# Where the moments, router scores and ranks of a batch are made

**Trace summary.** One profiled execution on the slowest core, in us unless ns is written; L12 is line 12 of the kernel. 1 busy time (PEld: TensorE's weight loads), 2 busy tenths in 40 slices (PEclk: granted clock), 3 DMA queues, 4 the chain that ended last, 5 costly groups with the idle time before them and its releaser, 6 DMA issues. The chain is left out here.

```text
span 2102.1 us, 29724 instructions
## 1 busy us (share of the span) xinstructions
PE 1637.4 (78%) x10510; PEld 935.8 (45%) x10510; DVE 1336.3 (64%) x2869; ACT 1393.0 (66%) x1258; POOL 272.9 (13%) x356
## 2 busy tenths in 40 slices
PE   4549698896978979788766378988889588998883
PEld 4323243332433334243321257776667435565552
DVE  1747558575574755658321457777775389999975
ACT  0079999999999999999998233333332265666520
POOL 0103223132221313223111100000000000000000
PEclk9889999999999999999998779898999688888886
DMA  3300000000000000000000200000000000000100
GB/s 115 127 1 1 1 1 1 2 1 2 1 1 2 1 2 1 2 2 1 1 1 0 78 1 8 9 8 8 8 8 1 20 1 20 20 20 20 40 21 21
DMA packets 30851, 30.49 MB, mean 15 GB/s; under 512 B 2628, under 2 KB 29936, under 8 KB 30704
## 3 DMA queue, kind: packets, MB, share of 16 engines
q1 hardware_dynamic: 30704, 28.57, 4.4%
HBM read 20.08 MB, written 8.49 MB: 14 GB/s over the span
## 5 line engine op out<-in xcount | busy, mean ns | idle before, releaser
L387 ACT ACTIVATE a_TP<-SC 128x2048 f32<-128x2048 f32 x288 | 571.6, 1985 | 117.4 <-PE SC L493 117.3
L393 ACT ACTIVATE a_TP<-a_TP 128x2048 f32<-128x2048 f32 x288 | 583.0, 2025 | 0.0
L515 PE MATMUL OB<-a_TP,a_VA 128*17 128x512 f32 (+3 forms) x3072 | 323.5, 518 | 4.2 <-POOL a_TP L362 4.2
L493 PE MATMUL SC<-a_QT,a_KT 64*128 64x512 f16 (+3 forms) x1536 | 183.4, 340 | 176.3 <-ACT a_TP L387 174.4
L362 POOL TENSOR_SCALAR_AFFINE_SELECT a_TP<-a_TP 128x512 f32<-128x512 f32 x256 | 190.3, 762 | 714.8 <-ACT a_TP L393 714.8
L493 PEld LDWEIGHTS SC<-a_QT,a_KT 64*128 64x128 f16 x1536 | 53.1, 96 | 400.7 <-ACT a_TP L387 373.2
L444 PE MATMUL AUX<-a_WQKV,a_HT 128*128 128x512 f32 x256 | 127.4, 625 | 4.9 <-DVE a_VR L681 3.8
L515 PEld LDWEIGHTS OB<-a_TP,a_VA 128*17 128x17 f32 x3072 | 62.1, 98 | 137.6 <-issue 107.0
L712 DVE COPY a_OS<-OB 128x512 f32<-128x512 f32 x64 | 43.9, 687 | 124.5 <-PE OB L515 123.6
L687 DVE COPY a_KT<-AUX 128x1024 f16<-128x1024 f16 x64 | 44.3, 692 | 107.2 <-PE AUX L459 107.2
L459 PE MATMUL AUX<-ident,a_QKS 128*128 128x128 f16 x1024 | 70.9, 224 | 13.0 <-DVE a_VR L681 12.8
(11 more groups left out here) (309 smaller groups left out, 3102.5 us busy)
## 6 DMA issues: line engine op xcount, KB each, us to landing
X<-in_L_attn_x_dram SPq DMA_DIRECT2D x8, 1024.0 KB, 5.3
out_dram<-t_EKV SPq DMA_DIRECT2D x8, 1024.0 KB, 4.4
wmod<-in_L_wmod_dram SPq DMA_DIRECT2D x2, 1536.0 KB, 8.2
r_ROWS<-mod_dram SPq DMA_DIRECT2D x8, 384.0 KB, 6.6
r_N<-in_L_ffn_W_dram SPq DMA_DIRECT2D x2, 640.0 KB
r_NQ<-in_L_ffn_W_qkv_dram SPq DMA_DIRECT2D x1, 768.0 KB
r_N<-in_L_ffn_W_dram SPq DMA_DIRECT2D x1, 682.0 KB
a_Z<-in_L_attn_w_q_dram SPq DMA_DIRECT2D x1, 256.0 KB, 2.9
```

The source lines that it names most:

```text
L387: nc.scalar.activation(TP[:, u % NTP], SC[:], ACT.Tanh, scale=1.0 / (50.0 * DK ** 0.5 * SPLIT_SCALE ** 2)).then_inc(s_th, 1)
L393: nc.scalar.activation(t, t, ACT.Exp, scale=50.0).then_inc(s_ex, 1)
L493: last = nc.tensor.matmul(SC[:, j, at:at + n], KT[rows, pair, i * P:(i + 1) * P], QT[rows, pair, n0:n0 + n], start=True, stop=True)
L515: last = nc.tensor.matmul(OB[m % 2][32 * j:32 * j + DK + 1, to:to + n], VA[:, i, 4 * q + j, :], TP[:, u % NTP, j, at:at + n], start=(i == ...
```

**Old kernel.**

- median of 3 runs: 2103.35 us (2099.89 to 2110.06)
- profiled execution, its own time: 2103.94 us
- its span: 2102.1 us
- mean granted TensorE clock: 0.896 of full speed
- busy: TensorE / VectorE / ScalarE / GpSimd: 78% / 64% / 66% / 13%
- attention's last write to X starts: 1165.06 us
- routed block's first row load / first tanh of its MLP: 1194.78 us / 1278.9 us

**Task.**

```python
h = _layernorm(x) * (1 + ca) + sa
x = x + ga * _L0_attn_ref(h, ...)          # 16 heads, softcap, causal, 1024 x 1024
h = _layernorm(x) * (1 + cb) + sb
x = x + gb * _L0_ffn_ref(h, ...)           # routed block
...                                         # L1: time mixing, experts

def _L0_ffn_ref(x, w_router, W_qkv, W_out, g1, g2, W1, W2, W3):
    scores = x @ w_router
    _, idx = jax.lax.top_k(scores, CAP)     # CAP = 128
    x_sel = jnp.take_along_axis(x, idx[:, :, None], axis=1)
    ...                                     # attention and gated MLP on the 128 selected rows
    return x.at[jnp.arange(Bq)[:, None], idx].set(x_proc)
```

**Patch.** In attention, VectorE makes the moments of the batch before (steps `RANK_STEPS` of units 9 to 16), its router scores from X less its mean, and, in units 30 to 35, the ranks themselves, by comparisons that count with `accum_out`; TensorE spreads the scores over rows (`score_rows`, units 26 to 29). Kept in SBUF are RANK, RSTD and NMR, a column for each tile of 128 tokens. The eighth batch has no attention after it: its moments, scores and ranks are made once in the routed block, in the first pass of `staggered` (`once`). The routed block loses its statistics, router, comparison and counting steps; the one-hot matrix is one comparison of a counting row with the rank columns, is used for the gather as it is, and is transposed for the scatter. The gate rows of all batches (GR) are loaded once at its start, ROWS holds two rows instead of three, and its next load waits for `selected` and `row` instead of `delta`. All step orders in the three `staggered` calls are new. The removed functions are in the listing above and left out here.

```diff
...
+    for n in range(4):
+        put(26 + n, ("score_rows", n))
+    RANK_STEPS = {9: ("stats0",), 10: ("stats1",), 11: ("moments",), 12: ("root",), 14: ("wrow", (0, 3)), 15: ((3, 6),),
+                  16: ((6, 8), "scaled"), 30: ("clear", 0), 31: (1,), 32: (2,), 33: (3,), 34: (4, 5), 35: (6, 7, "sum")}
+    RANK_LINKS = 3 + RSQRT_LINKS + 1 + 3 + 1 + NT + 1
...
+        SCR = LV
+        CNT = STATS[:].rearrange("p i c -> p (i c)")[:, 0:3 * NT].rearrange("p (k i) -> p k i", k=3)
+        VRF = VR[:].rearrange("p i c -> p (i c)")
+        WROW, WR, PRODUCT = VRF[:, 0:D], VRF[:, D:2 * D], VRF[:, 2 * D:4 * D].bitcast(BF16)
+        QKF = QKA[:].rearrange("p m i c -> p (m i c)")
+        SROW, JUNK = QKF[:, 0:T], QKF[:, T:2 * T].bitcast(BF16)
+        LOW = st.enter_context(nc.sbuf_tensor("a_LOW", [P, P], BF16))
...
+                with sp.Fori(1, B) as b:
+                    sp.wait_ge(s_va1, b + 1)
+                    sp.dma_start(WROW.rearrange("p (h c) -> p h c", h=2),
+                                 g["mod_dram"][0, 2 * CB:2 * CB + 2, bass.ds(b - 1, 1), :].rearrange(
+                                     "v b c -> b v c").to_broadcast([P, 2, P])).then_inc(s_wr, 16)
+                    sp.dma_start(WR, w_router.unsqueeze(0).to_broadcast([P, D])).then_inc(s_wr, 16)
...
+                    elif stage == "score_rows":
+                        pe.wait_ge(s_scr, b + 1)
+                        for t in range(2):
+                            last = nc.tensor.matmul(aux[:, t * P:(t + 1) * P],
+                                                    SCR[:, 2 * n + t:2 * n + t + 1].to_broadcast([P, P]), ident[:],
+                                                    start=True, stop=True)
...
+                    elif stage == "score_rows":
+                        last = nc.vector.tensor_copy(SROW[:, n * D:(n + 1) * D], aux[:, 0:D])
...
+                def rank(b, what, link):
+                    rb = b - 1
+                    rows = RANK[:, bass.ds(rb * NT, NT)]
+                    if what in ("stats0", "stats1"):
+                        if what == "stats0":
+                            wait_apart(dve, s_auxf, uses("project_out", 3, rb)[0])
+                        for i in range(4 * int(what[-1]), 4 * int(what[-1]) + 4):
+                            last = nc.vector.bn_stats(STATS[:, i, :], X[:, rb * NT + i, :])
+                        if what == "stats1":
+                            last.then_inc(c_rank, 1)
+                            link.k += 1
+                    elif what == "moments":
+                        wait_apart(dve, c_rank, link.before + link.k)
+                        for i in range(NT):
+                            last = nc.vector.bn_aggr(MV[:, i, :], STATS[:, i, :])
+                        link(last)
+                        link(nc.vector.tensor_scalar(LV[:], MV[:, :, 1], 1e-5, None, ALU.add))
+                    elif what == "root":
+                        rsqrt(dve, nc, link, LV[:], LR[:], LT[:])
+                        nc.vector.tensor_copy(g["RSTD"][:, bass.ds(rb * NT, NT)], LR[:])
+                        nc.vector.scalar_tensor_tensor(out=g["NMR"][:, bass.ds(rb * NT, NT)], in0=MV[:, :, 0], scalar=-1.0,
+                                                       in1=LR[:], op0=ALU.mult, op1=ALU.mult)
+                    elif what == "wrow":
+                        wait_apart(dve, s_wr, 32 * b)
+                        link(nc.vector.tensor_tensor(WROW, WROW, WR, ALU.mult))
+                    elif isinstance(what, tuple):
+                        for i in range(*what):
+                            k = i - what[0]
+                            last = nc.vector.scalar_tensor_tensor(out=PRODUCT[:, k * D:(k + 1) * D], in0=X[:, rb * NT + i, :],
+                                                                  scalar=MV[:, i, 0:1], in1=WROW, op0=ALU.subtract, op1=ALU.mult,
+                                                                  accum_out=SCR[:, i:i + 1])
+                        link(last)
+                    elif what == "scaled":
+                        nc.vector.tensor_tensor(SCR[:], SCR[:], LR[:], ALU.mult).then_inc(s_scr, 1)
+                    elif what == "clear":
+                        dve.wait_ge(s_low, 2)
+                        wait_apart(dve, s_auxf, uses("score_rows", 3, b)[0])
+                        wait_apart(dve, s_scr, b + 1)
+                        link(nc.vector.memset(CNT[:], 0.0))
+                    elif what == "sum":
+                        link(nc.vector.tensor_tensor(CNT[:, 0], CNT[:, 0], CNT[:, 1], ALU.add))
+                        nc.vector.tensor_tensor(rows, CNT[:, 0], CNT[:, 2], ALU.add)
+                        link.done()
+                    else:
+                        i, sc = what, SCR[:, what:what + 1]
+                        if i:
+                            nc.vector.tensor_scalar(JUNK[:, 0:i * P], SROW[:, 0:i * P], sc, 0.0, ALU.is_ge, ALU.add,
+                                                    accum_out=CNT[:, 0, i:i + 1])
+                        nc.vector.tensor_scalar(JUNK[:, i * P:T], SROW[:, i * P:], sc, 0.0, ALU.is_gt, ALU.add,
+                                                accum_out=CNT[:, 1, i:i + 1])
+                        last = nc.vector.scalar_tensor_tensor(out=JUNK[:, T:T + P], in0=SROW[:, i * P:(i + 1) * P], scalar=sc,
+                                                              in1=LOW[:], op0=ALU.is_equal, op1=ALU.mult,
+                                                              accum_out=CNT[:, 2, i:i + 1])
+                        link(last)
...
+                        if first and u == 16:
+                            nc.vector.memset(SCR[:], 0.0).then_inc(s_scr, 1)
+                        if not first:
+                            for what in RANK_STEPS.get(u, ()):
+                                if what == "stats0":
+                                    ranks = Linker(dve, c_rank, b - 1, RANK_LINKS)
+                                rank(b, what, ranks)
...
+            elif which == 3 and first:
+                step(1, B - 1)
...
+                rows(0, 0)
+                sp.dma_start(WROW.rearrange("p (h c) -> p h c", h=2),
+                             rows_dram[0, 2 * CB:2 * CB + 2, B - 1:B, :].rearrange("v b c -> b v c").to_broadcast(
+                                 [P, 2, P])).then_inc(s["router_row"], 16)
+                for b in range(B):
+                    sp.dma_start(GR[:, b, :].rearrange("p (h c) -> p h c", h=2),
+                                 rows_dram[0, 2 * GB:2 * GB + 2, b:b + 1, :].rearrange("v b c -> b v c").to_broadcast(
+                                     [P, 2, P])).then_inc(s["gates"], 16)
+                rows(1, 1)
                 with sp.Fori(1, B // 2) as j:
                     for n in range(2):
-                        sp.wait_ge(s["delta"], 2 * j + n - 1)
+                        sp.wait_ge(s["selected"], 2 * j + n - 1)
+                        sp.wait_ge(s["row"], 2 * j + n - 1)
                         rows(n, 2 * j + n)
...
+                def score_rows7(n, b):
+                    pe.wait_ge(s["scores7"], 1)
                     for i in range(NT):
...
+                        last = nc.tensor.matmul(BK[1][2 + i // 4][:, (i % 4) * P:(i % 4 + 1) * P],
+                                                SCR[:, i:i + 1].to_broadcast([P, P]), ident[:], start=True, stop=True)
+                    last.then_inc(s["score_rows7"], 1)
...
                 def one_hot_t(n, b):
                     pe.wait_ge(s["one_hot"], b + 1)
+                    wait_apart(pe, s["added"], 4 * b + 2)
                     for i in range(NT):
-                        last = nc.tensor.transpose(BK[n][i // 4][:, (i % 4) * P:(i % 4 + 1) * P], PT[n][:, i, :], ident[:])
+                        last = nc.tensor.transpose(BK[n][i // 4][:, (i % 4) * P:(i % 4 + 1) * P], PM[n][:, i, :], ident[:])
                     last.then_inc(s["one_hotT"], 1)
                 def gather(n, b):
-                    pe.wait_ge(s["one_hotT_out"], b + 1)
+                    pe.wait_ge(s["one_hot"], b + 1)
+                    wait_apart(pe, s["z"], 2 * b + 2)
+                    wait_apart(pe, s["added"], 4 * b + 3)
...
+                staggered(pe, [(0.028, gather), (0.151, one_hot_t), (0.171, transpose2(U, "u1T", "u1", 3, 0)), (0.372, qkv), (0.491, scores(0)),
+                               (0.568, scores(1)), (0.622, scores(2)), (0.831, exp_transposed(0)), (0.909,
+                               exp_transposed(1))],
+                              [(0.005, scores(3)), (0.02, exp_transposed(2)), (0.053, exp_transposed(3)), (0.154, heads), (0.27, transpose2(U,
+                               "headsT", "heads_out", 1, 0)), (0.363, attended), (0.384, transpose2(U, "u2T", "u2",
+                               1, D)), (0.391, hidden), (0.589, processed), (0.772, scattered(0)), (0.774,
+                               scattered(1)), (0.89, scattered(2)), (0.941, scattered(3))],
```

(103 more changed lines are left out.)

159 lines of the change are left out of this document (48 added, 111 removed).

**Effect.** Change in run time: -3.0%.

The changed kernel takes 2041.89 us (median of 4 runs, 2036.89 to 2046.70) against 2104.70 us (4 runs, 2099.89 to 2110.06): a ratio of 0.9701, 95% interval 0.9663 to 0.9738. The profiled execution took 2038.38 us, its span 2036.0 us, 66.1 us under that of before.

| stage | before, us | after, us | gain |
|---|---|---|---|
| start to attention's first tanh | 119.0 | 116.3 | 2.7 |
| that tanh to attention's last write to X | 1046.1 | 1061.6 | -15.6 |
| to the routed block's first row load | 29.7 | 31.1 | -1.3 |
| to its first MLP tanh | 84.1 | 82.8 | 1.3 |
| seven batches on, to its last MLP tanh | 364.0 | 280.8 | 83.2 |

A forecast was written before the change was run, and what follows sets the result against it. TensorE and its hand-overs with VectorE were taken to set the routed block's pace. Gains of 91 us there and 7 at its start, less 6 in attention, about 92 us, gave 2,011 us, 80% range 1,975 to 2,058.

The forecast's parts named there:

- TensorE's work and the hand-overs with VectorE set the pace: Routed block: TensorE, filling 44 to 45 of 50 us, and its hand-overs with VectorE set the 52.0 us batch pace.
- 10 us of TensorE and 19 us of VectorE go: Routed block, per batch: score-row products and counting matmuls leave TensorE; statistics, router products, comparisons and root chain leave VectorE.
- about 39 us remain: Routed block: expected pace near 39 us a batch, seven intervals of 13 us giving 91 us gained.
- About 35 us of work and 4 of idle time: Routed block: about 35 us of TensorE work left a batch, plus the idle time such a chain keeps.
- 16 us of ScalarE: Routed block: ScalarE's share of a 50 us stretch before the change, as the prediction read it.
- The row wait shrinks: Routed block: the wait for reloaded rows, 25.9 us in all, shrinks with gates resident and loads not awaiting a batch's end.
- The routed block's start is 5 to 10 us earlier: First batch needs no ranks of its own, against the last batch's moments, scores and comparisons and ten row loads.
- Attention loses 6 us: Attention takes on about 25 us of VectorE and 2 us of TensorE work a batch; most fits, 6 us charged.
- the lag that was foreseen: Attention: where norm steps leave VectorE no gaps, its lag can reach the score matmuls; 6 us charged.
- 91 + 7 - 6: Gain in us: 91 from the routed block's pace, 7 from its earlier start, less 6 in attention; about 92.

**Why the prediction held its direction but not its sum.**

It foresaw 92 us of gain, 2,011 us; measured were 62.8 us by the medians and 66.1 by the spans. The time is inside the range of 1,975 to 2,058 us. Main cause: the routed block's pace fell from 52.0 to 40.1 us a batch (83.2 us in seven intervals), and this took two things at once, the rank steps leaving the block, VectorE's above all, and a new order of steps, with a shorter way to the gather, that fills the time. With the old work of both engines put back into the new order the pace was 50.8 us; with the work left out of the old order it was 49.3 us, and 48.1 us with the rows loaded early there too.

- *TensorE's work and the hand-overs with VectorE set the pace; 10 us of TensorE and 19 us of VectorE go, so about 39 us remain.* The pace came out near that, at 40.1 us, but by luck in part. About 35 us of work and 4 of idle time were foreseen; in the five middle intervals TensorE was busy 37.6 us and idle 2.0. The 35 us was 45 less 10, and 45 us is TensorE's share of 50 us, not of a 52 us batch. 8.9 us of TensorE and 16.8 us of VectorE went. (Its 16 us of ScalarE holds for one of the two stretches read, 16.6; the other has 13.5.) What the prediction left out is the order: it took the pace for TensorE's work plus the idle time that the chain keeps. In the new order TensorE's work alone, put back, made the pace 44.5 us; VectorE's alone, put back, made it 51.0 us, by letting TensorE wait 11 us a batch for normalized rows. In the old order the removal of all of it brought 2.7 us, since VectorE, busy 22.3 of 49.2 us, spent the freed time in waits.
- *The row wait shrinks.* It did, and in the new order it matters more than in the old one: early rows were worth 1.2 us a batch in the old order without rank work (49.3 to 48.1), 4.1 in the new (44.2 to 40.1).
- *The routed block's start is 5 to 10 us earlier.* From the first row load to the first tanh of the MLP it is 1.3 us earlier. The gate and row loads keep VectorE idle for 6.4 us, then the eighth batch's moments and scores run, and TensorE, with that batch's score rows ahead of the first gather in its order, idles 20.8 us. With no rank work anywhere this stretch took 69.1 us, and 71.8 us with the gate rows loaded at the start, against 82.8 us here: what the first batch saves goes to the eighth.
- *Attention loses 6 us.* Its stretch from first tanh to last write of X is 15.6 us longer. VectorE took on 23.8 us in 130, about as foreseen, and mostly had room for it: with the comparisons, the bulk of that work, left out, attention was not shorter. Of 13.1 us that six batches lost, unit 23 of a batch's 36 score units has 5.8, where VectorE's normalization stretch had no gap left. This is the lag that was foreseen, and all that the charge of 6 us covers. Unit 14 has 1.2, and units 2 to 4 have 6.1, where TensorE's issue stops in the middle of a group of matmuls. Each such stop ends 1.2 to 1.6 us after a block of instructions has landed; that TensorE waits for its code is likely, not shown. The last 2.9 us of the stretch come after the last exp, where VectorE still compares for the batch before; with the comparisons left out 1.8 of them were gone.
- *Nothing was charged to the rest.* In the two profiled executions the start up to the first tanh gained 2.7 us, and the stretch from attention's last write up to the first row load and the last phase lost 1.3 and 4.2. The start and the last phase do the same work in both kernels, and over all nine kernels profiled they took 115.8 to 119.5 and 454.4 to 463.6 us: these two differences lie within that spread and can't be put down to the change. The stretch between took 29.4 to 29.7 us in the three kernels with the old block and 29.6 to 31.3 in the six with the changed one; no run looked into that.

So the forecast's 91 + 7 - 6 became 83.2 + 1.3 - 15.6 + 2.7 - 1.3 - 4.2 = 66.1 us. The sharpest miss is attention (9.6 us), then the block's pace (7.8), then its start (5.7).

Open: which of the moved steps in the new order (gather at the start of the front half, normalized rows and one-hot matrix a batch ahead, the spread of the rest) carries its part wasn't tried, nor was the shorter way to the gather, which reads the one-hot matrix itself and no longer its copied transpose. The put-back steps read constants and stood where their old neighbours stand, which may not be the best place for them.

**What to carry to other kernels.**

Work that is taken out of one stage of engines bound to a fixed order gives back little until the order is made anew around the gap: here 2.7 us a batch in the old order (3.9 with the rows loaded early too) and 11.9 us in the new one. Before charging moved work by its size, look where its new engine has no gap at all; of 15 us of comparisons a batch nothing was seen to reach the scores, while some 5 us of router products ahead of a full stretch seem to have delayed the next scores by 1 us in each batch. A load that waits for the end of a batch is to be judged by the order that it stands in: the same wait was worth 1.2 us in one and 4.1 us in the other.

**What the runs showed of the hardware.**

Comparisons that count with `accum_out` (the count is a second operation, an add) are slower than those that only write. The same width, f32 in and bf16 out, before the change and after it (two fences):

```profile
1368.33 0.61 DVE L1271 TENSOR_SCALAR r_ET<-r_PM,r_SCR 128x768 bf16<-128x768 f32 x1
```

```profile
1149.60 1.01 DVE L790 TENSOR_SCALAR_CACHE_REDUCE a_QKA<-a_QKA,a_LV 128x768 bf16<-128x768 f32 x1
1150.53 0.09 DVE L790 DVE_READ_ACCUMULATOR a_QKA<-a_QKA,a_LV 128x1 f32 x1
```

768 columns take 0.61 us without and 1.01 us with the counter, and reading the counter is an instruction of its own, of 0.09 us. The Trainium skill, on the page "VectorE: DVE Perf Modes", section "The perf-mode tier table", has `tensor_scalar` on fp32 in SBUF at the doubled rate and `tensor_tensor` and `tensor_reduce` capped at the single one; an estimate from its 0.96 GHz gives 768 / 0.96 - 768 / 1.92 = 400 ns between the two rates. The trace agrees, with 0.40 us.

TensorE's granted clock, over a stretch a mean between its two levels of 1.2 and 2.4 GHz, fell with TensorE's idle time within the routed block when the rank work was gone: 0.91 at 2.0 us of idle time a batch (after the change), 0.87 at 5.6 (rows loaded late), 0.82 at 7.1 (old order, rows loaded early). TensorE was busy 37.6, 39.5 and 40.9 us with the same matmuls. The mean alone doesn't give that time, as it covers idle time too: with VectorE's old work put back it was 0.81, and the same matmuls took 39.0 us. The clock records of that trace show TensorE at the lower level for 20.5 us a batch, busy in 8.7 of them; in the run at 0.82 it was busy in 12.3 of 17.1.

Issue stops of 0.5 to 2.1 us, 30 in six runs, each ended 1.2 to 1.6 us after 16 KB landed on a queue that carries instructions. They came where a loop's body had grown, at one place of it, and in none of the three runs with the body as it was. That TensorE waits for its code there wasn't tested.
